# Dense node work in two ranges of groups: 72 beside one attention's gathers, 26 beside another's

**Profiler page.** One profiled execution on the slowest core, in us unless ns is written; L12 is line 12 of the kernel. 1 busy time (PEld: TensorE's weight loads), 2 busy tenths in 40 slices (PEclk: granted clock), 3 DMA queues, 4 the chain that ended last, 5 costly groups with the idle time before them and its releaser, 6 DMA issues. The chain is left out here.

```text
span 6668.4 us, 77234 instructions
## 1 busy us (share of the span) xinstructions
PE 3267.6 (49%) x14018; PEld 2417.5 (36%) x14018; DVE 3342.1 (50%) x9136; ACT 2377.5 (36%) x7764; POOL 4309.8 (65%) x4201
## 2 busy tenths in 40 slices
PE   1146613573373333329986663987300033764765
PEld 0134312342342332227764442866300032443333
DVE  7454424441174123329977876769400285654544
ACT  0144213321131012227758883324100053654443
POOL 0275745476665757777517874757777477777777
PEclk9755555685555555559997776988655556776776
DMA  0595379624543972217777775974444495433432
GB/s 12 122 257 144 93 142 192 134 84 121 133 117 88 131 118 73 71 57 216 221 200 217 234 221 146 299 229 129 95 106 106 104 295 164 123 107 106 138 112 87
DMA packets 1420161, 957.69 MB, mean 144 GB/s; under 512 B 171594, under 2 KB 1309289, under 8 KB 1419899
## 3 DMA queue, kind: packets, MB, share of 16 engines
q1 hardware_dynamic: 972682, 555.57, 31.1%
q0 software_dynamic: 136656, 232.62, 16.1%
q10 hardware_dynamic: 310688, 168.22, 8.5%
HBM read 549.60 MB, written 457.15 MB: 151 GB/s over the span
## 5 line engine op out<-in xcount | busy, mean ns | idle before, releaser
L124 POOL DMA_INDIRECT att_got<-X1A,coli x392 | 461.6, 1177 | 324.0 <-DMA att_spare<-in_ident 188.7
L124 POOL DMA_INDIRECT n_sum_v<-EW,coli x392 | 387.9, 989 | 323.7 <-issue 113.0
L531 PE MATMUL n_sum_acc<-n_sum_v,n_sum_same 128*128 128x129 f32 x784 | 198.2, 435 | 605.8 <-DMA n_sum_v<-EW,coli 279.8
L124 POOL DMA_INDIRECT att_got<-H,coli x392 | 369.9, 944 | 130.0 <-issue 119.2
L124 POOL DMA_INDIRECT e_sum_v<-in_x,coli x196 | 192.6, 983 | 347.4 <-SPq L482 288.0
L531 PEld LDWEIGHTS n_sum_acc<-n_sum_v,n_sum_same 128*128 128x128 f32 x784 | 173.2, 326 | 630.8 <-issue 444.2
L1863 PE MATMUL att_d_ps_z<-Wzg,att_d_x_t 128*128 128x256 f32 x784 | 288.4, 532 | 210.9 <-DVE att_d_z L1906 121.3
L531 PE MATMUL e_sum_acc<-e_sum_v,e_sum_same 128*128 128x129 f32 x784 | 196.5, 434 | 352.7 <-issue 127.6
L531 PEld LDWEIGHTS e_sum_acc<-e_sum_v,e_sum_same 128*128 128x128 f32 x784 | 173.1, 326 | 377.4 <-issue 361.0
L1863 PEld LDWEIGHTS att_d_ps_z<-Wzg,att_d_x_t 128*128 128x128 f32 x784 | 199.1, 266 | 273.4 <-ACT att_d_x_t L1873 106.3
L2148 DVE COPY att_terms<-att_got 128x8 f32 (+2 forms) x196 | 30.4, 184 | 534.1 <-DMA att_got<-H,coli 503.9
(11 more groups left out here) (454 smaller groups left out, 11974.6 us busy)
## 6 DMA issues: line engine op xcount, KB each, us to landing
X1A<-dense_rows SPq DMA_DIRECT2D x98, 272.0 KB
H<-dense_res SPq DMA_DIRECT2D x98, 264.0 KB
RAW<-gat1sum_sums ACTq DMA_DIRECT2D x49, 520.0 KB
gat1rows_rows<-RAW SPq DMA_DIRECT2D x49, 520.0 KB
RAW<-e_sum_sums ACTq DMA_DIRECT2D x98, 258.0 KB
RAW<-n_sum_sums ACTq DMA_DIRECT2D x98, 258.0 KB
e_sum_krow<-keys SPq DMA_DIRECT2D x98, 256.0 KB
n_sum_krow<-keys SPq DMA_DIRECT2D x98, 256.0 KB
```

What stands on the lines that cost most here:

```text
L124: return pool.indirect_dma_start(out, None, table, bass.IndirectOffsetOnAxis(ap=index, axis=0))
L531: m = pe.matmul(self.acc[s % 2][:, u, 0:self.w], self.same[:, s, u, :], self.v[:, s, u, :], start=True, stop=True)
```

**Starting point.**

| | us |
|---|---|
| median of 3 runs (lowest, highest) | 6667.92 (6666.88, 6669.92) |
| profiled execution | 6670.2, span 6668.4 |
| GpSimd busy | 4309.8 (65%) |
| VectorE busy | 3342.1 (50%) |
| TensorE busy | 3267.6 (49%) |
| ScalarE busy | 2377.5 (36%) |
| 392 gathers of the first attention (att_got<-X1A): busy, mean of one | 461.6, 1.177 |
| 392 gathers of the second attention (att_got<-H): busy, mean of one | 369.9, 0.944 |

**Computes.**

```python
def _gat_layer(x, W, a_src, a_dst, b, src, dst, heads, out_c):
    h = (x @ W).reshape(n, heads, out_c)
    e = jax.nn.leaky_relu(alpha_s[src] + alpha_d[dst], NEG_SLOPE)
    m = jax.ops.segment_max(e, dst, num_segments=n)
    ex = jnp.exp(e - m[dst])
    ...
x = _layernorm(x + _L0_gnn_ref(x, ...))   # hypergraph convolution
x = _layernorm(x + _L1_gnn_ref(x, ...))   # two attention layers, 4 heads and 1
x = _layernorm(x + _L2_gnn_ref(x, ...))   # third: h = x @ W_pre + b_pre, sum over edges, MLP
x = _layernorm(x + _L3_gnn_ref(x, ...))   # fourth: message passing with edge filters
```

**Modification.** Dense2 takes a range of groups: its first 72 groups run in the first attention phase, the other 26 in the second. VectorE and ScalarE walk through edge groups and dense groups with a new function, in blocks of 8 edge groups with 12 dense groups (first) or 4 (second). In the loop the two are interleaved; in the rounds ahead of the loop and behind it all edge groups of a block come first and its dense groups after them. TensorE and SyncE walk through the dense groups alone. The second attention has two PSUM banks for its lines in place of three.

```diff
--- before.py
+++ after.py
@@ -667,6 +667,34 @@
         at(q)
 
 
+def side_by_side(eng, last, steps, per, last_b, steps_b, per_b):
+
+    lead = max([-(-n // per) for n, _ in steps] + [0])
+    lead_b = max([-(-n // per_b) for n, _ in steps_b] + [0])
+
+    def at(r):
+        for base, k, end, run in ((r * per, per, last, steps), (r * per_b, per_b, last_b, steps_b)):
+            for g0 in range(base, base + k):
+                for n, step in run:
+                    if 0 <= g0 + n < end:
+                        step((g0 + n) // SLOTS, (g0 + n) % SLOTS)
+
+    for r in range(-max(lead, lead_b), 0):
+        at(r)
+    whole = min((last - max([n for n, _ in steps] + [0])) // per, (last_b - max([n for n, _ in steps_b] + [0])) // per_b)
+    with eng.Fori(0, whole) as i:
+        taken = 0
+        for j in range(per):
+            for n, step in steps:
+                step(i * (per // SLOTS) + (j + n) // SLOTS, (j + n) % SLOTS)
+            while taken < (j + 1) * per_b // per:
+                for n, step in steps_b:
+                    step(i * (per_b // SLOTS) + (taken + n) // SLOTS, (taken + n) % SLOTS)
+                taken += 1
+    for r in range(whole, max(-(-last // per), -(-last_b // per_b))):
+        at(r)
+
+
 def in_pairs(last, *steps):
 
     def run(i, s):
@@ -1801,8 +1829,10 @@
 class Dense2:
 
 
-    def __init__(self, f, T, S, out):
-        self.T, self.S, self.out = T, S, out
+    def __init__(self, f, T, S, out, first, groups, per, per_b):
+        part = slice(first * U * P, (first + groups) * U * P)
+        self.X2, self.X3, self.out, self.S = T["X2"][part, :], T["X3"][part, :], out[part, :], S
+        self.groups, self.per, self.per_b = groups, per, per_b
         self.x, self.xb, self.z, self.x3, self.w, self.o = (
             f.sb(f"d2_{n}", [P, SLOTS, U, C]) for n in ("x", "xb", "z", "x3", "w", "o"))
         self.x_t = f.sb("d2_x_t", [P, SLOTS, U * P])
@@ -1828,12 +1858,12 @@
             q = i * SLOTS + s
             sp.wait_ge(self.xb_ready, free(q))
             sp.wait_ge(self.turned, free(q))
-            sp.dma_start(self.x[:, s], groups_of(self.T["X2"])[q]).then_inc(self.loaded[s], 16)
+            sp.dma_start(self.x[:, s], groups_of(self.X2)[q]).then_inc(self.loaded[s], 16)
 
         def store_x3(i, s):
             q = i * SLOTS + s
             sp.wait_ge(self.x3_ready, done(q))
-            sp.dma_start(groups_of(self.T["X3"])[q], self.x3[:, s]).then_inc(self.x3_stored[s], 16)
+            sp.dma_start(groups_of(self.X3)[q], self.x3[:, s]).then_inc(self.x3_stored[s], 16)
 
         def store_o(i, s):
             q = i * SLOTS + s
@@ -1843,8 +1873,8 @@
 
     def finish(self, sp):
         for s in range(SLOTS):
-            sp.wait_ge(self.x3_stored[s], 16 * (stores_of(NODE_GROUPS, s) + 1))
-            sp.wait_ge(self.o_stored[s], 16 * (stores_of(NODE_GROUPS, s) + 1))
+            sp.wait_ge(self.x3_stored[s], 16 * (stores_of(self.groups, s) + 1))
+            sp.wait_ge(self.o_stored[s], 16 * (stores_of(self.groups, s) + 1))
 
     def tensor_steps(self, pe):
         def turn(i, s):
@@ -2079,7 +2109,7 @@
             ])
 
 
-def attention_phase(nc, T, A, S, name, H, table, kept, norm=None, whole=False):
+def attention_phase(nc, T, A, S, name, H, table, kept, norm, whole=False):
 
 
 
@@ -2115,14 +2145,14 @@
         carry = f.sb("carry", [HT, 2, H])
         ps_carry = f.ps("ps_carry", [P, 512]) if whole else None
         m = f.sb("m", [P, H, ET])
-        turns = 3
+        turns = 2 if whole else 3
         ps_line = f.ps("ps_line", [P, turns, 512])
         copied = f.sem("copied")
         loaded, stage, turned, turned_back, sent, fetched, exps, carried = (
             f.sem(n) for n in ("loaded", "stage", "turned", "turned_back", "sent", "fetched", "exps", "carried"))
         gathered, stored = f.sems("gathered"), f.sems("stored")
         primed = prime_stores(f, stored, 2, S.ident_dram)
-        norm = norm(f) if norm else None
+        norm = norm(f)
         block = f.block()
         iters = EDGE_GROUPS
         marks = {}
@@ -2149,7 +2179,7 @@
                                         got[:, s, k, :, C:C + 2 * H].rearrange("p u k -> p k u"))
                 t.then_inc(copied, 1)
 
-            pipelined(dve, iters, [(0, take_terms)], norm.vector_steps(dve) if norm else ())
+            side_by_side(dve, iters, [(0, take_terms)], norm.per, norm.groups, norm.vector_steps(dve), norm.per_b)
             n = 0
 
             def step(*ins):
@@ -2266,8 +2296,7 @@
 
         @block.tensor
         def _(pe):
-            if norm:
-                pipelined(pe, iters, [], norm.tensor_steps(pe))
+            pipelined(pe, norm.groups, norm.tensor_steps(pe))
             pe.wait_ge(copied, EDGE_GROUPS + SLOTS)
             for c in range(2):
                 for h in range(H):
@@ -2317,7 +2346,7 @@
                 for k in range(2):
                     act.dma_start(groups_of(kept[k])[i * SLOTS + s], got[:, s, k, :, 0:C]).then_inc(stored[s], 16)
 
-            pipelined(act, iters, [(0, keep)], norm.scalar_steps(act) if norm else ())
+            side_by_side(act, iters, [(0, keep)], norm.per, norm.groups, norm.scalar_steps(act), norm.per_b)
             act.wait_ge(stage, marks["logits"])
             act.activation(t1[:], t1[:], ACT.Exp).then_inc(exps, 1)
             act.activation(t2[:], t2[:], ACT.Exp).then_inc(exps, 1)
@@ -2332,9 +2361,8 @@
                              .to_broadcast([HT, ET])).then_inc(loaded, 16)
             sp.dma_start(earlier[:], A["earlier"]).then_inc(loaded, 16)
             sp.dma_start(edge_keys[:, 1, :], T["last"][0:1, 0:ET].to_broadcast([HT, ET])).then_inc(loaded, 16)
-            if norm:
-                norm.sync_start(sp)
-                pipelined(sp, iters, [], norm.sync_steps(sp))
+            norm.sync_start(sp)
+            pipelined(sp, norm.groups, norm.sync_steps(sp))
             sp.wait_ge(stage, marks["tiles"])
             dst = T["ends"][0:H, :].rearrange("h (k c p) -> k p c h", k=2, p=HT)
             with nc.allow_non_contiguous_dma(reason="one value per tile, head and end"):
@@ -2345,8 +2373,7 @@
             sp.dma_start(ends[:], T["ends"][0:H, :].unsqueeze(0).to_broadcast([HT, H, 2 * ET])).then_inc(fetched, 16)
             for s in range(SLOTS):
                 sp.wait_ge(stored[s], 32 * (stores_of(iters, s) + 1))
-            if norm:
-                norm.finish(sp)
+            norm.finish(sp)
 
 
 def gat_sum(nc, T, S, name):
@@ -3128,13 +3155,14 @@
 
         dense_1(nc, T, A, S)
         attention_phase(nc, T, A, S, "att1", HEADS, T["X1A"], (T["XS"], T["XD"]),
-                        norm=lambda f: Dense2(f, T, S, out))
+                        norm=lambda f: Dense2(f, T, S, out, 0, 72, 8, 12))
         gat_sum(nc, T, S, "gat1sum")
         fix_pass(nc, S, "gat1fix", 0, T["RAW260"], HC + HEADS)
         gat_rows(nc, T, S, "gat1rows")
         if upto == "h2":
             return T
-        attention_phase(nc, T, A, S, "att2", 1, T["H2"], (T["HS"], T["HD"]), whole=True)
+        attention_phase(nc, T, A, S, "att2", 1, T["H2"], (T["HS"], T["HD"]),
+                        norm=lambda f: Dense2(f, T, S, out, 72, 26, 8, 4), whole=True)
         gat2_stream(nc, T, S)
         if upto == "x2":
             return T
```

**Estimate beforehand.** GpSimd's gathers were taken to bound both attentions. First: 15 + 398 + 58 + 80 + 3 + 47 = 601 us against 599; second 37 us more; together about +39 us, 6707 us; stated 6705 us, range 6665 to 6735.

**After the run.** The edit cost 0.62% of the run time.

The changed kernel takes 6707.52 us (median of 5 runs, 6702.54 to 6714.4) against 6667.92 us: a ratio of 1.0062, 95% interval 1.0047 to 1.0076, so slower by about 40 us. Its profiled execution has a span of 6712.5 us, against 6668.4 us.

A forecast was written before the change was run, and what follows sets the result against it.

The forecast's parts named there:

- GpSimd's queue sets the pace, and its gathers carry a charge from the dense work: Both attentions: GpSimd's gathers set the pace; those under VectorE's 128x512 tensor_tensor are lengthened, 91 us by the page's means.
- The charge moves with the groups: Each dense group charges the gathers 0.93 us; moving 26 groups moves 24 us into the second attention, removing none.
- The tail of the first attention: Behind the first attention's loop: edge groups 40 to 47 (80 us), last dense groups (47 us), then edge group 48.
- The second attention: Second attention: 24 us of charge, about 10 us of pipeline fill, about 3 us of tail, 37 us more.
- The rival that would have made it faster: Both attentions: DMA and VectorE load density stretches gathers, not groups; kernel about 6630 us; chance of over 0.2% faster 0.12.

**Why the prediction was right.**

The prediction was 6705 us, from terms that add up to 39 us more than before; measured were 6707.52 us against 6667.92 us, 40 us more.

**The cause.** Moving 26 of the 98 dense groups beside the second attention's gathers made that phase 36.7 us longer (535.1 to 571.8 us), and the 30 us that the first attention's gathers gained (596 to 566 us between first and last start) were lost again behind its loop. There VectorE and ScalarE take edge groups 40 to 47 first and ten unfinished dense groups after them, so that the last term copy comes 37 us behind the last gather's start, before 3 us. With the rounds behind the loop interleaved and nothing else changed, the first attention fell by 38.5 us to 628.0 us, and the kernel came to 1.0007 of the time before (0.9997 to 1.0016), from 1.0062. So this tail is worth nearly all of the 40 us, and the move as such is an even trade: 34.3 us off the first attention, 34.5 us onto the second, of which some 15 us are a stop of GpSimd while the second attention fills.

**GpSimd's queue sets the pace, and its gathers carry a charge from the dense work.** This step was right. With the three 128x512 tensor_tensor operations of a dense group cut to one column and every DMA kept, the mean gather fell from 1.100 to 0.951 us and from 0.990 to 0.947 us, and the time by about 80 us. With 0.5 MB of stores added for each dense group the means stayed at 1.090 and 0.989 us. It is VectorE's work, not the DMA load: a gather is long when it begins under a VectorE operation with both inputs in SBUF (162 gathers of the first attention before begin under a tensor_tensor, mean 1.492 us) and 0.94 us otherwise.

**The charge moves with the groups.** The forecast was 0.93 us a group wherever it runs, 24 us for the 26 that move, 58 us for 62 in the first attention. Measured above the 369.9 us that 392 gathers need alone: 61 us in the first attention, 18 us in the second, together 79 us against 92 us before. The principle held, since most of the charge went with the groups. That a group costs 0.93 us wherever it runs did not: it was 0.85 us in the first attention (61.2 / 72) and 0.70 us in the second (18.1 / 26), where the forecast was over by 6 us. A charge falls due when a gather begins under one of the operations, and how often depends on how they lie in time: 1.65 gathers per dense group began under a tensor_tensor before, 1.33 in the first attention after, 1.19 in the second. Why fewer meet there was not tested.

**The tail of the first attention.** The forecast had edge groups 40 to 47 taken first, then ten unfinished dense groups in 47 us, then edge group 48, and the last copy 601 us behind the first gather. The trace has 45 us (from the copy of edge group 47 to that of edge group 48) and 603 us. The order and the sum were right. The 47 us were less firm than they look: ten groups at the forecast's own 5.5 us are 55 us, and the step from there to 47 us was an estimate without a working.

**The second attention.** The forecast was 24 us of charge, 10 us of fill, 3 us of tail, 37 us in all. Measured were 18.1, 14.9 and about 4 us, 36.7 us in all. The total is closer than its terms: the charge was over by 6 us and the fill was under by 5 us, and that the two cancel is luck. The fill is a stop of GpSimd of 14.9 us. VectorE and ScalarE have dense steps ahead of their first edge group; the first load of x came 20.9 us behind the first gather, and 27 us of dense steps and the waits between them followed before the first term copy.

**The rival that would have made it faster** was that gathers are stretched by a crowded machine and nearly return to 0.94 us at a lower density. They did not: the mean was 1.100 us beside 1.5 dense groups per edge group. What came of it is small: the two charges together fell by 12 us, and with the rounds behind the loop interleaved by 15 us (427.3 + 389.4 against 461.6 + 369.9), and there GpSimd's new stop of 14.8 us in the second attention took it all.

**What to carry to other kernels.**

When work is moved from beside one GpSimd-bound phase to beside another, ask what it charges GpSimd's own instructions: if the charge is per unit of work, the move is nearly a zero sum, and each extra place pays a new fill and a new drain. Read a software pipeline's rounds outside the loop with the same care as the loop: here edge groups first, dense groups after them left 45 us of dense work ahead of the last edge group, 36 us of it with no gather beside it, and the same steps in the loop's order took 38.5 us off that phase. A charge like this is found by sorting the lengthened instructions by what the neighbouring engine is running when each begins, and proved by shrinking the neighbour's operation while all DMAs stay.

**What the runs showed of the hardware.**

- A gather of 128 rows by an indirect DMA takes GpSimd 0.94 us, and up to 1.99 us where it begins under the first of two fp32 tensor_tensors of 128x512 (0.68 us each) that follow one another on VectorE, all inputs in SBUF. What counts is what VectorE runs as the gather begins: 79 gathers before that were reached by a tensor_tensor only later had a mean of 0.943 us and none took over 0.953 us.
- Gathers that begin under the gain, whose scalar_tensor_tensors read one tensor from PSUM, stay at 0.943 us (85 before). Those that begin under the fourth layer's 128x128 scalar_tensor_tensors, which read two tensors in SBUF, are lengthened a little: 1.004 us in the mean of 45 and 1.112 us at most, in the run where the tensor_tensors were cut to one column.
- 49 MB more of stores (0.5 MB for each of 98 groups), from SyncE's queue, left the length of the gathers as it was: 1.090 and 0.989 us, against 1.100 and 0.990 us.
- The kernel before had medians of 6667.92 and 6693.95 us in two sets of runs, 0.4% apart, more than half of the effect studied: only ratios taken side by side, and phases within a trace, are compared above.
